# Chunks in line instead of in a loop, the load of x ahead of the inverse on the DMA queue, and GpSimd's two diagonal products behind the substitution

**Profiler page.** How to read it: one execution, slowest core, us unless ns; L and a number is a source line. 1 busy time by engine, 2 the same in 40 slices (tenths; PEclk the granted TensorE clock), 3 DMA queues, 4 the chain that set the end, 5 groups by cost and what they waited for, 6 DMA issues and landing times.

```text
span 1598.8 us, 51434 instructions
## 1 busy us (share of the span) xinstructions
PE 1283.1 (80%) x21312; PEld 946.1 (59%) x21312; DVE 968.1 (61%) x1797; ACT 677.7 (42%) x1000; POOL 1060.7 (66%) x1244
## 2 busy tenths in 40 slices
PE   1436548888998979888889979897888889899886
PEld 1413337575766666565757666675757576667575
DVE  6444465767585846675575847666675758573331
ACT  1322324454454526363544536362535445453331
POOL 4001757777868676886777686867777787868910
PEclk9656656999999979999999989999999999998997
DMA  7931121222314041414123140404131231403100
GB/s 184 64 67 39 32 60 39 47 75 43 80 27 96 11 88 29 91 32 91 31 46 77 30 94 4 105 18 91 33 75 46 42 80 28 95 12 81 31 8 5
DMA packets 195891, 89.04 MB, mean 56 GB/s; under 512 B 168256, under 2 KB 182848, under 8 KB 195392
## 3 DMA queue, kind: packets, MB, share of 16 engines
q1 hardware_dynamic: 195648, 85.60, 25.7%
HBM read 64.06 MB, written 21.50 MB: 54 GB/s over the span
## 4 chain that ended last, share of the span: by engine, by line
PE 52%; issue 12%; DVE 11%; DMA 7%; POOL 7%; ACT 6%; SPq 4%; POOLq 0%; DVEq 0%; ACTq 0%
PE conv_bank L575 8%; PE pair L583 8%; PE pair L653 5%; PE pair L591 5%; DVE cv L1172 4%; POOL diagw L448 3%; PE pair L676 3%; PE pair L739 3%; POOL inverse L485 3%; DMA inverse_scratch<-inverse 3%; DMA xc<-x_scratch 2%; SPq L350 2%; PE pair L669 2%; PE pair L720 2%; PE pair L687 2%
## 5 line engine op out<-in xcount | busy, mean ns | idle before, releaser
L1172 DVE SCALAR_TENSOR_TENSOR cv<-conv_bank,conv_sb,cv 128x256 f32<-128x256 f32 x768 | 315.9, 475 | 229.7 <-ACT cv L914 229.5
L485 POOL TENSOR_TENSOR inverse<-inverse,outer 128x31 f32<-128x31 f32 (+15 forms) x496 | 318.1, 641 | 38.9
L483 POOL TENSOR_TENSOR outer<-blocks,inverse 128x31 f32<-128x31 f32 (+15 forms) x496 | 285.5, 576 | 74.9 <-DMA blocks<-blocks_scratch 40.5
L575 PE MATMUL conv_bank<-xc,w_qk_sb 128*128 128x268 f32 x512 | 178.9, 480 | 143.2 <-DVE cv L1172 75.4
L583 PE MATMUL pair<-w_v_sb,xc 128*64 128x512 f32 x1024 | 228.1, 598 | 0.0
L575 PEld LDWEIGHTS conv_bank<-xc,w_qk_sb 128*128 128x128 f32 x512 | 104.4, 225 | 190.6 <-DVE cv L1172 97.4
L448 POOL TENSOR_TENSOR diagw<-scan_start,w_tok 128x1024 f32<-128x1024 f32 x32 | 60.8, 1901 | 223.4 <-DVE w_tok L1204 152.3
L914 ACT ACTIVATE cv<-conv_bank,conv_sb 128x256 f32<-128x256 f32 x256 | 111.9, 475 | 175.7 <-PE conv_bank L575 134.4
L459 POOL TENSOR_TENSOR qk<-qk,cum 128x1024 f32<-128x1024 f32 x64 | 154.0, 2427 | 17.4 <-issue 13.8
L583 PEld LDWEIGHTS pair<-w_v_sb,xc 128*64 128x64 f32 x1024 | 71.1, 138 | 136.9 <-issue 135.0
L496 POOL TENSOR_TENSOR zo<-zo,zg 128x1024 f32<-128x1024 f32 x32 | 80.9, 2529 | 97.0 <-ACT zo L976 77.3
(11 more groups left out here) (149 smaller groups left out, 2362.3 us busy)
## 6 DMA issues: line engine op xcount, KB each, us to landing
decay<-decay_scratch SPq DMA_DIRECT2D x64, 256.0 KB, 5.2
cum<-cum_scratch SPq DMA_DIRECT2D x64, 256.0 KB, 4.3
blocks<-blocks_scratch SPq DMA_DIRECT2D x16, 512.0 KB, 3.6
inverse_scratch<-inverse SPq DMA_DIRECT2D x16, 512.0 KB, 2.7
V<-inverse_scratch SPq DMA_DIRECT2D x64, 128.0 KB, 3.4
blocks_scratch<-Lt_lo SPq DMA_DIRECT2D x32, 128.0 KB, 3.2
blocks_scratch<-Lt_hi SPq DMA_DIRECT2D x32, 128.0 KB, 3.3
xc<-x_scratch SPq DMA_DIRECT2D x16, 134.0 KB, 2.9
```

The lines of the kernel that those rows point to most:

```text
L483: link(tt(part, blocks[:, 0:r, r:r + 1].broadcast_to([LANES, r, w]), inverse[:, r:r + 1, r:BLK].broadcast_to([LANES, r, w]), ALU.mult), 2 * n)
L485: link(tt(inverse[:, 0:r, r:BLK], inverse[:, 0:r, r:BLK], part, ALU.subtract), 2 * n + 1)
L575: mm(bank_a[n % 2][:, 0:B * CW], w_qk_sb[:, 128 * n:128 * n + 128], xc[:, at.par, :, :].rearrange("p b t -> p (b t)"), start=True, stop=Tr ...
L1172: ins = stt(c4, bank_a[k][:, 0:B * CW].rearrange("p (b t) -> p b t", t=CW)[:, :, tap:tap + C], conv_sb[:, n, tap:tap + 1], c4, ALU.mult, A ...
```

**Timings so far.**

| | us |
|---|---|
| median of 3 runs (1599.62 to 1603.65) | 1601.7 |
| profiled execution | 1600.56 |
| its span | 1598.8 |
| PE busy | 1283.1 (80%) |
| POOL busy | 1060.7 (66%) |
| DVE busy | 968.1 (61%) |
| ACT busy | 677.7 (42%) |

**Task.**

```python
qkvz = layernorm(x) @ W_in
qkv = silu(causal_conv(qkv, 4 taps)); beta = sigmoid(b); g = -A * softplus(a + dt_bias)
def step(S, inp):                       # for each of the 1024 positions
    S = S * exp(g_t)
    pred = einsum('bhk,bhkv->bhv', k_t, S)
    S = S + einsum('bhk,bhv->bhkv', k_t, (v_t - pred) * beta_t)
    o = einsum('bhk,bhkv->bhv', q_t, S)
y = norm_w * rms_norm(o) * silu(z)
x = x + y @ W_o
x = x + s2 * (relu(s1 * (relu(s0 * ([n, -n] @ K0)) * 2) @ K1) * 2) @ K2    # n = layernorm(x)
```

**Modification.** All 16 chunks are written out, on every engine. On the queue, the load of x for chunk c+3 goes ahead of the store and reload of the inverse for c+1. On POOL, the two diagonal products for c+2 go behind links 28 to 31 of the substitution instead of ahead of them. The arithmetic is the same.

```diff
--- before.py
+++ after.py
@@ -237,12 +237,7 @@
 
         def each_chunk(eng, chunk):
 
-            chunk(fixed(0))
-            chunk(fixed(1))
-            with eng.Fori(0, 5) as i:
-                chunk(At(2 * i + 2, 0, i + 1, 2, i))
-                chunk(At(2 * i + 3, 1, i + 1, 3, i))
-            for c in range(12, NC):
+            for c in range(NC):
                 chunk(fixed(c))
 
         def flags(at):
@@ -391,14 +386,14 @@
                         load_cum(n1, q)
                 if prev:
                     store(m1, 1)
-                if nxt:
-                    put_inverse(n1)
-                    get_inverse(n1)
                 sp.wait_ge(*is_empty("Wo0", at))
                 load_residual(at, 1)
                 if nxt3:
                     sp.wait_ge(*is_full("V1", n1))
                     load_x(n3)
+                if nxt:
+                    put_inverse(n1)
+                    get_inverse(n1)
                 if nxt2:
                     put_blocks(n2)
                     get_blocks(n2)
@@ -518,12 +513,10 @@
                     substitute(n1, 22, 26)
                 gate(at, 1)
                 if nxt:
-                    substitute(n1, 26, 28)
+                    substitute(n1, 26, BLK)
                 if nxt2:
                     diagonal(n2, 0)
                     diagonal(n2, 1)
-                if nxt:
-                    substitute(n1, 28, BLK)
 
             each_chunk(pool, chunk)
 
```

**Predicted.** TensorE was taken to set the pace of a steady chunk, its waits running through POOL and the DMA queue. Sum: 1601.7 - 68 (x) - 14 (loop) + 6 (given back), about 1526 us, range 1497 to 1560; faster 0.94.

**Effect.** New time over old: 1.0148, so slower.

| | before | after |
|---|---|---|
| median, us | 1600.7 | 1625.3 (1615.3 to 1630.4) |
| ratio, 95% interval | 1 | 1.0148 (1.0093 to 1.0202) |
| profiled span | 1598.8 | 1621.9 |
| PE busy | 1283.1 | 1309.5 |
| DVE busy | 968.1 | 1019.6 |

The account below looks back on a forecast made before the run.

Parts of the forecast that it names:

- the last links fit into POOL's idle time: On POOL, links 28 to 31 fit into the idle time ahead of its diagonal products, so the inverse is ready earlier.
- the scans keep their start: On VectorE, the scans start when they did before, although POOL's diagonal products move behind links 28 to 31; no cost charged.
- The load of x ahead of the inverse: On the DMA queue, x lands before TensorE asks for it, so the first convolution's 14 waits go: minus 68 us.
- The loop: All chunks in line: a loop chunk takes 87.7 us, one in line 84.6; minus 30 for ten, taken as minus 14.
- the other side: Straight code fetched late at every chunk on all engines, over 6 us a chunk, eats the gain: 1610 us; slower 0.03.
- Given back, 6 us: On POOL, with 5 us less per chunk, substitution has little idle time and diagonal products may come late: plus 6 us.

**Why the prediction was wrong.**

**The main cause: POOL's diagonal products were moved from in front of the last four links of the substitution to behind them, and so the scaling of queries and keys ran beside VectorE's second scan.** The second scan needs the second diagonal product, so it starts when that ends. What POOL does next decides how the scan fares. Before, these were small links (112 elements a partition and fewer): the scan took 2.45 us and the copy of its last column 0.21. After, it was a product of 1024 elements a partition: the scan took 4.36 us and the copy 2.13, 3.8 us more, in 15 of the 16 chunks, ahead of the products that free PSUM for layer 0. With the products put back in front the kernel takes 1542.9 us instead of 1625.3; with the products left behind and POOL made to wait for the copy it takes 1542.9 too. The products moved alone make the kernel 2.6% slower (1638.7 us, beside 1602.5).

**The step that failed:** I said that the last links fit into POOL's idle time and that the scans keep their start, and charged nothing for what would then run beside them. The start was right (646.02 us against 646.18). I asked when each engine would be free, and not what would overlap. The trace of the kernel before had two hints. While the second scan ran, a link of 112 elements took 2.28 us where its neighbours took 0.38 and 0.34, so something already stood still there:

```profile
646.56 2.28 POOL L485 TENSOR_TENSOR inverse<-inverse,outer 128x112 f32<-128x112 f32 x1
```

And at its start, where the scaling follows the diagonal products at once, one scan and its copy already took 4.34 and 2.13 us.

The Trainium skill has a mechanism for this, in "SBUF — State Buffer", section "SBUF: two separate sides": GpSimd and VectorE have one pair of ports in common, which one instruction holds to its end, and a VectorE operation in a mode with two ports, or with two inputs in SBUF beside a GpSimd operation that reads SBUF, needs it too. The trace agrees. The two scalings after, one by one:

```profile
648.20 4.32 POOL L454 TENSOR_TENSOR qk<-qk,cum 128x1024 f32<-128x1024 f32 x1
```

is the second; the first runs from 645.88 to 648.20, 2.3 us. The scan, issued at 646.02, ends at 650.38, some 2.2 us behind the first scaling; the second scaling ends at 652.52, as long behind the scan; and the copy, issued at 650.42, ends at 652.55, with that scaling. Each seems to stand still until the one ahead of it is through. The ports themselves no row shows; that the overlap is the cause rests on the two runs above. The products behind the scan, which read PSUM, take 0.68 us in both kernels.

**The loss is larger than the delay, by the clock.** TensorE waits 62.7 us for `Lt_hi` after, and 8.1 with the products in front: 54.6 us. The other 20 of the 75 us between the two spans (1621.9 and 1546.8) are mainly work at the lower clock: TensorE is busy 1309.5 us against 1283.3 for the same instructions. Behind the wait, layer 0 took 2.05 us for its eight products instead of 1.13; from 653 to 656 us the granted clock was 0.53, with TensorE idle for 4.48 us ahead, where it was 1.00 from 640 to 645. The mean of the run was 0.871 against 0.892. That an idle stretch leads to 1.2 GHz is also the rule of the Trainium skill, "TensorE: Matmul & The Clock Gate", Part 1.

**The load of x ahead of the inverse: right in mechanism, too large by a factor of three.** I put it at 68 us, the whole of its waits. They did go (67.7 us before, 5.7 after). But where the products moved too, the two waits stood one behind the other in the same chunk, and the wait for `Lt_hi` hid that for x by itself: with the products moved alone x waits were down to 8.8 us, and in that setting the place of x changed nothing that could be measured (1638.7 and 1637.6 us). Without the moved products it brought 22 us, 1564.9 to 1542.9. There the waits for x fell by 49 us (59.3 to 10.1), but TensorE's idle stretches in the middle of the corner products grew by 17 (4.4 to 21.7, up to 3.5 each), and it worked at half clock behind them: its busy time rose by 15 (1268.4 to 1283.3). That leaves 17, and the two spans differ by 18. With the four decay loads issued later in the chunk, both went, and the kernel took 1492.6 us, 50 less. The kernel after has these stretches too (17.8 us).

**The loop: right in direction, too small.** I put its removal at 14 us, half of what the chunks behind the loop seemed to save, on the thought that the last chunks have shorter waits anyway. Written out alone, the chunks brought 37 us (1602.5 to 1564.9). So the other side that I had priced, straight code fetched late on all engines at over 6 us a chunk (1610 us), did not happen, though the measured time lies near it. The trace before has gaps on TensorE where an iteration begins, with no releaser:

```profile
757.24 1.09 PE L732 MATMUL pair<-ident,zo 128*128 128x128 f32 x8 [1.28 <-issue]
...
760.84 0.44 PE L703 MATMUL pair<-T,Lt_hi 32*32 32x32 f32 x16 [1.24 <-issue]
```

In these two groups of products they come to some 12 us over the run; in line TensorE's busy time is also lower (1268.4 us instead of 1283.1) and its waits for x are shorter (59.3 instead of 67.7), which is about the rest.

The Trainium skill, "Runtime: NRT & Kernel Launch", section "Instruction fetch mechanics", has a taken branch to a page of instructions that is not at hand stall until that page is fetched, and calls the crossing of pages in code in line mostly hidden. The first agrees with the 37 us; the second does not hold where TensorE runs hundreds of small products just behind a burst of loads, if the stretches inside the corner products are fetches, as I take them: they move through the row by about ten products in two chunks, but no row shows a fetch.

**Luck.** With the products put back in front, the other two parts take 1542.9 us, only 17 above the forecast of 1526. That is partly luck: the term for x was 46 us too large and that for the loop 23 too small.

**Given back, 6 us.** I had charged this for diagonal products that come late because POOL has too little idle time left. In the chunk shown they did not come late. POOL did run short, but for another reason: the blocks came back 5.6 us later in the chunk shown (first link at 674.57 us instead of 668.99), since the Gram products were late, and POOL waited 183.4 us for them instead of 40.5. With POOL's wait for the copy added, that wait was 76.5 us and the kernel was fast; with the products in front it was 47.1. So POOL's idle time was a result of the delay and not its cause.

**What to carry to other kernels.**

Before moving an instruction into idle time, write down what its engine will do next and beside which instruction of the neighbour it will then run; GpSimd and VectorE in particular are not independent, and a wait on GpSimd can be worth more than its early start. A wait that ends last hides others behind it, and a gain by removing one is only the distance to the next: judge the parts of a change one by one. After a gain, look where bursts of transfers now fall: spreading them (50 us) was worth more here than the loop's removal (37) or the load of x ahead (22).

**What the runs showed of the hardware that I had not expected.**

- A copy of 16 elements a partition on VectorE takes 0.18 to 0.21 us, and 2.13 beside a GpSimd product of 1024; the profile shows this as a long instruction and not as a wait.
- TensorE can stand still for up to 3.5 us between two products with no wait between them, at a place that moves by about ten products in two chunks. This went (21.7 to 0.9 us) when 1 MB of replicating loads was moved to another place of the chunk, with a gain of 3% (ratio 0.9624 to 0.9324).
- A loop of five iterations with two chunks each cost 37 us, some 7 us an iteration, on a kernel whose iteration takes 175 us.
